# A four-layer convolution kernel: layer 3's forward transform on four PSUM banks, its mode sums in PSUM, layer 1's input sums on GpSimd

**Profiler page.** The page is one execution under the profiler, slowest core; times in us unless marked ns, Lnnn a source line. Parts: engine busy times, 40 slices in busy tenths (PEclk is TensorE's granted clock), DMA queues, the critical chain, the costliest instruction groups (busy, mean ns, idle before and its releaser), DMA issues.

```text
span 2493.9 us, 180885 instructions
## 1 busy us (share of the span) xinstructions
PE 2343.2 (94%) x80492; PEld 1555.1 (62%) x80492; DVE 1847.5 (74%) x3315; ACT 1629.6 (65%) x2941; POOL 285.1 (11%) x199
## 2 busy tenths in 40 slices
PE   4999899999999999999999999999999988999765
PEld 2556566666666667666666676666566656675455
DVE  6658787877777777677777767676798778867658
ACT  3667677777777777777777777777777752212340
POOL 0100021111000000010000000000132002223112
PEclk9999999999999999999999999999999989999888
DMA  6889989987888888778888888987777750100213
GB/s 205 246 260 298 259 272 304 306 271 218 246 256 259 268 260 264 220 220 248 258 262 268 264 250 234 254 239 219 210 211 211 217 183 4 60 4 2 77 44 137
DMA packets 164743, 529.41 MB, mean 212 GB/s; under 512 B 40400, under 2 KB 41228, under 8 KB 163728
## 3 DMA queue, kind: packets, MB, share of 16 engines
q1 hardware_dynamic: 164400, 527.68, 71.0%
q0 software_dynamic: 224, 0.06, 0.0%
HBM read 459.79 MB, written 67.78 MB: 212 GB/s over the span
## 4 chain that ended last, share of the span: by engine, by line
PE 85%; DVE 7%; DMA 3%; issue 2%; SPq 2%; ACT 1%; DVEq 0%; ACTq 0%
PE pc L1561 26%; PE pc L1546 17%; PE py L1590 9%; PE pn L1577 8%; PE pw L1577 5%; PE pc L1673 4%; PE pw L1548 4%; PE pn L1548 4%; PE pc L1689 3%; PE py L1673 2%; DMA patch<-planes_d 2%; SPq L484 1%; DMA X<-xt 1%; DVE R L1449 1%; DVE mhl L1085 1%
## 5 line engine op out<-in xcount | busy, mean ns | idle before, releaser
L1561 PE MATMUL pc<-patch,fwx 64*32 64x512 f16 x24576 | 854.9, 380 | 17.7 <-DMA patch<-planes_d 11.7
L1079 DVE TENSOR_TENSOR sqr<-sqr,sqi 128x512 f32<-128x512 f32 x768 | 486.2, 688 | 434.5 <-ACT sqi L800 420.0
L1546 PE MATMUL pc<-patch,fwx 64*32 64x512 f16 x12288 | 724.5, 378 | 5.6 <-DMA patch<-planes_x 5.5
L1087 DVE TENSOR_TENSOR mhl<-mag,mhl 128x512 f16<-128x512 f32 x768 | 621.7, 810 | 26.3
L1561 PEld LDWEIGHTS pc<-patch,fwx 64*32 64x32 f16 x24576 | 452.4, 92 | 254.7 <-issue 36.6
L1546 PEld LDWEIGHTS pc<-patch,fwx 64*32 64x32 f16 x12288 | 400.1, 92 | 216.8 <-issue 52.5
L808 ACT ACTIVATE mag<-sqr 128x512 f32<-128x512 f32 x768 | 458.3, 631 | 17.5 <-DVE sqr L1079 17.4
L1577 PE MATMUL pn<-patch,fwx 64*32 64x512 f16 x6144 | 437.0, 383 | 0.9 <-issue 0.9
L1577 PE MATMUL pw<-patch,fwx 64*32 64x512 f16 x6144 | 437.0, 383 | 0.0
L1548 PE MATMUL pn<-patch,fwx 64*32 64x512 f16 x6144 | 387.8, 379 | 0.0
L1548 PE MATMUL pw<-patch,fwx 64*32 64x512 f16 x6144 | 386.4, 377 | 0.0
(11 more groups left out here) (220 smaller groups left out, 2254.7 us busy)
## 6 DMA issues: line engine op xcount, KB each, us to landing
patch<-planes_x SPq DMA_DIRECT2D x1024, 136.2 KB, 4.2
patch<-planes_d SPq DMA_DIRECT2D x1024, 136.2 KB, 2.7
patch<-planes_d SPq DMA_DIRECT2D x256, 545.0 KB, 5.5
planes_d<-HL SPq DMA_DIRECT2D x12, 714.0 KB, 6.9
out<-X SPq DMA_DIRECT2D x32, 256.0 KB, 2.8
X<-xt SPq DMA_DIRECT2D x24, 256.0 KB, 6.2
planes_d<-HL SPq DMA_DIRECT2D x16, 374.0 KB, 6.2
planes_x<-HL SPq DMA_DIRECT2D x6, 714.0 KB, 7.3
```

Source lines behind the costliest of these rows:

```text
L1079: nc.vector.tensor_tensor(sqr[:, p, :], sqr[:, p, :], sqi[:, p, :], ALU.add).then_inc(power_done, 1)
L1087: ins = nc.vector.tensor_tensor(mhl[:, par, 1, ORDER[i], :], mag[:, ORDER[i], :], mhl[:, par, 0, ORDER[i], :], ALU.subtract)
L1546: nc.tensor.matmul(quadrant(re_bank[ri], half, img), fwx[rows, buf, wt, 4 + 2 * kt + ri, :], moving, start=first, stop=kt == wt == 1)
L1561: last = nc.tensor.matmul(quadrant(bank, half, img), fwx[64 * t:64 * t + 64, buf, wt, 2 * kt + ri, :], window(buf, img, t, half, h, 4 * kt ...
```

**Timings so far.**

| | us |
|---|---|
| median of 3 runs | 2493.43 (2490.78 to 2499.3) |
| profiled execution, its own time | 2495.82 |
| span of the profile | 2493.9 |
| TensorE busy | 2343.2 (94%) |
| VectorE busy | 1847.5 (74%) |
| ScalarE busy | 1629.6 (65%) |
| GpSimd busy | 285.1 (11%) |
| layer 3, from the first transposition to the end of the forward transform | 2339.3 to about 2420.7 |
| GpSimd's low part of image 1 (7.44) starts, its borders end | 2083.96, 2099.17 |

**Task.**

```python
def reference(x, L0_conv_filters, L0_conv_w1, L0_conv_b1, L1_conv_weight, L2_conv_w1, L2_conv_b1, L2_conv_w2,
              L2_conv_b2, L3_conv_weights1):
    # 24 complex 15x15 filters for each channel, their magnitude, a 768 -> 32 mix, a norm over each image
    x = x + _L0_conv_ref(_gn(x), L0_conv_filters, L0_conv_w1, L0_conv_b1)
    # a 5x5 convolution of reflected borders, written there with FFTs
    x = x + _L1_conv_ref(_gn(x), L1_conv_weight)
    # a depthwise 3x3 convolution, its filters made from the pooled input
    x = x + _L2_conv_ref(_gn(x), L2_conv_w1, L2_conv_b1, L2_conv_w2, L2_conv_b2)
    x = x + _L3_conv_ref(_gn(x), L3_conv_weights1)
    return x

def _L3_conv_ref(x, weights1):
    x_ht = dht(x)                                       # discrete Hartley transform over both axes
    res = compl_mul2d(x_ht[:, :, :m1, :m2], weights1)   # 16x16 modes, a 32x32 channel mix for each
    out_ht = jnp.zeros((B, Co, S1, S2), dtype=x.dtype).at[:, :, :m1, :m2].set(res)
    return dht(out_ht)
```

**Modification.**

`x1` leaves VectorE: GpSimd adds the original input to images 2 and 3, 16 operations of 512 columns, in program order after the sums of images 0 and 1 and before all low parts; VectorE keeps the statistics (`in_stats`) at the places where it had the sums. In layer 3's forward the transposed tiles go to four banks in turn (two of `py`, two of `pc`), `xT` has four slots and `xhl` three, the column transform keeps two banks of `pc` instead of four, and TensorE transposes two tiles ahead instead of one. The orders of ScalarE and VectorE in a group change with it. `R` becomes a part of `pw` in PSUM, and the reductions of images 2 and 3 move ahead among the splits of rows and the final additions.

```diff
 ACT_TILES = (0, 1, 3)
+XSLOTS = 3
 BLOCKS = 4
...
         XX = sb("XX", [P, 2, B, 2, C], F32, s3)
-        R = sb("R", [P, 2, B, C], F32, s3)
         RH = sb("RH", [P, 2, 2, B * C], F16, s3)
...
         xg = sb("xg", [P, B, CHUNK], F32, s4)
-        xhl = sb("xhl", [P, 2, 2, B, CHUNK], F16, s4)
-        xT = sb("xT", [P, 2, 2 * B * P], F16, s4)
+        xhl = sb("xhl", [P, XSLOTS, 2, B, CHUNK], F16, s4)
+        xT = sb("xT", [P, 4, 2 * B * P], F16, s4)
         Z = sb("Z", [P, 2, 2, CHUNK], F16, s4)
...
         py16 = py[:, :, :].bitcast(F16)
+        pc16 = pc[:, 2:4, :].bitcast(F16)
+        turned = [py16[:, 0, :], py16[:, 1, :], pc16[:, 0, :], pc16[:, 1, :]]
...
+            for b in range(2, B):
+                gp.wait_ge(xn_in[b % 2], 16 * (NCH + 1))
+                gp.wait_ge(in_done, b - 1)
+                for i in range(NCH):
+                    part = slice(i * CHUNK, (i + 1) * CHUNK)
+                    xb = X[:, b * NPIX:(b + 1) * NPIX][:, part]
+                    nc.gpsimd.tensor_tensor(xb, xb, xin[b % 2][:, part], ALU.add).then_inc(x1_done, 1)
             for k in range(2 * B):
...
-                if b == 0 and q >= 2:
-                    act.wait_ge(xT_done, 4 * (q - 1))
-                nc.scalar.activation(xhl[:, q % 2, 0, b, :], X[:, b * NPIX + q * CHUNK:b * NPIX + (q + 1) * CHUNK],
+                if b == 0 and q >= XSLOTS:
+                    act.wait_ge(xT_done, 4 * (q - XSLOTS + 1))
+                nc.scalar.activation(xhl[:, q % XSLOTS, 0, b, :], X[:, b * NPIX + q * CHUNK:b * NPIX + (q + 1) * CHUNK],
                                      ACT.Identity, bias=shift[:, b:b + 1], scale=rstd[:, b:b + 1]).then_inc(xg_hi, 1)
...
                     act.wait_ge(row_group, q - 1)
-                nc.scalar.activation(Z[:, q % 2, 0, :], pc[:, q % 4, :], ACT.Identity).then_inc(z_hi, 1)
+                nc.scalar.activation(Z[:, q % 2, 0, :], pc[:, q % 2, :], ACT.Identity).then_inc(z_hi, 1)
...
                     act.wait_ge(xT_done, t + 1)
-                    if t >= 2:
-                        act.wait_ge(col_tile, t - 1)
-                    nc.scalar.activation(xT[:, t % 2, :], py16[:, t % 2, :], ACT.Identity).then_inc(xT_act, 1)
+                    if t >= 4:
+                        act.wait_ge(col_tile, t - 3)
+                    nc.scalar.activation(xT[:, t % 4, :], turned[t % 4], ACT.Identity).then_inc(xT_act, 1)
+                    if q + 1 < GROUPS and n < 2:
+                        high_chunk(q + 1, n)
                     if n == 0 and q >= 1:
                         columns_high(q - 1)
-                    if q + 1 < GROUPS:
-                        high_chunk(q + 1, n)
-                if q + 1 < GROUPS:
-                    high_chunk(q + 1, B - 1)
+                    if q + 1 < GROUPS and n == 1:
+                        high_chunk(q + 1, 2)
+                        high_chunk(q + 1, 3)
             columns_high(GROUPS - 1)
...
-            def x1(b, i):
-
-                if i == 0:
-                    ve.wait_ge(xn_in[b % 2], 16 * (NCH + 1))
-                    ve.wait_ge(in_done, b - 1)
-                part = slice(i * CHUNK, (i + 1) * CHUNK)
-                xb = X[:, b * NPIX:(b + 1) * NPIX][:, part]
-                nc.vector.tensor_tensor(xb, xb, xin[b % 2][:, part], ALU.add).then_inc(x1_done, 1)
-                if i > 0:
-                    in_stats(b, i - 1)
-
             def in_stats(b, i):
...
                     if k == 1:
-                        x1(3, i)
+                        in_stats(3, i)
                     if k == 2 * B - 2 and i % 2 == 1:
...
                         evict(0, i, i + 1)
-                        x1(2, 2 * i - 8)
-                        x1(2, 2 * i - 7)
-                    in_stats(2, NCH - 1)
+                        in_stats(2, 2 * i - 8)
+                        in_stats(2, 2 * i - 7)
                     tile_stats(0, NCH - 1)
...
                 last = tile_stats(k, NCH - 1)
-                if k == 1:
-                    in_stats(3, NCH - 1)
                 if JOBS[k][0] == 2:
...
-            def low_chunks(q, b0):
-
+            def normal_chunks(q, b0):
+
+                if q > 0:
+                    ve.wait_ge(xg_ready, 4 * (q - 1) + b0 + 2)
                 for b in range(b0, b0 + 2):
...
                         rstd[:, b:b + 1], shift[:, b:b + 1], ALU.mult, ALU.add)
-                link(last)
-                for b in range(b0, b0 + 2):
-                    ve.wait_ge(xg_hi, 4 * q + b + 1)
-                    nc.vector.tensor_tensor(xhl[:, q % 2, 1, b, :], xg[:, b, :], xhl[:, q % 2, 0, b, :],
-                                            ALU.subtract).then_inc(xg_ready, 1)
+                return last
+
+            def low_chunk(q, b):
+
+                ve.wait_ge(xg_hi, 4 * q + b + 1)
+                nc.vector.tensor_tensor(xhl[:, q % XSLOTS, 1, b, :], xg[:, b, :], xhl[:, q % XSLOTS, 0, b, :],
+                                        ALU.subtract).then_inc(xg_ready, 1)
...
                 ve.wait_ge(z_hi, q + 1)
-                nc.vector.tensor_tensor(Z[:, q % 2, 1, :], pc[:, q % 4, :], Z[:, q % 2, 0, :],
+                nc.vector.tensor_tensor(Z[:, q % 2, 1, :], pc[:, q % 2, :], Z[:, q % 2, 0, :],
                                         ALU.subtract).then_inc(z_lo, 1)
-            low_chunks(0, 0)
-            low_chunks(0, 2)
+            def turned_tile(q):
+
+                t = 4 * q + 2
+                ve.wait_ge(xT_done, t + 1)
+                if t >= 4:
+                    ve.wait_ge(col_tile, t - 3)
+                nc.vector.tensor_copy(xT[:, t % 4, :], turned[t % 4]).then_inc(xT_dve, 1)
+
+            for b0 in (0, 2):
+                link(normal_chunks(0, b0))
+                low_chunk(0, b0)
+                low_chunk(0, b0 + 1)
             for q in range(GROUPS):
                 if q + 1 < GROUPS:
-                    low_chunks(q + 1, 0)
+                    normal_chunks(q + 1, 0)
+                    link(normal_chunks(q + 1, 2))
+                    low_chunk(q + 1, 0)
                 if q >= 1:
                     columns_low(q - 1)
-                t = 4 * q + 2
-                ve.wait_ge(xT_done, t + 1)
-                ve.wait_ge(col_tile, t - 1)
-                nc.vector.tensor_copy(xT[:, t % 2, :], py16[:, t % 2, :]).then_inc(xT_dve, 1)
-                if q + 1 < GROUPS:
-                    low_chunks(q + 1, 2)
+                turned_tile(q)
+                for b in range(1, B):
+                    if q + 1 < GROUPS:
+                        low_chunk(q + 1, b)
             columns_low(GROUPS - 1)
...
+
+            R = pw[:, 0:2 * B * C].rearrange("p (k b o) -> p k b o", k=2, b=B)
+
             def reduce_modes(b, kt):
...
                     reduce_modes(b, kt)
-            for p in range(2):
-                rows_low(p, 0)
-                rows_low(p, 1)
-                for g in range(BLOCKS):
-                    add(16 * p + 4 * g)
-                    if g + 2 < BLOCKS:
-                        rows_low(p, g + 2)
-                    if p == 0 and g < 3:
-                        for b, kt in (((2, 0), (2, 1)), ((3, 0), ), ((3, 1), ))[g]:
-                            reduce_modes(b, kt)
+            reduce_modes(2, 0)
+            rows_low(0, 0)
+            reduce_modes(2, 1)
+            rows_low(0, 1)
+            add(0)
+            rows_low(0, 2)
+            reduce_modes(3, 0)
+            add(4)
+            rows_low(0, 3)
+            reduce_modes(3, 1)
+            add(8)
+            add(12)
+            rows_low(1, 0)
+            rows_low(1, 1)
+            for g in range(BLOCKS):
+                add(16 + 4 * g)
+                if g + 2 < BLOCKS:
+                    rows_low(1, g + 2)
...
                 pe.wait_ge(xg_ready, 4 * (t // 4 + 1))
-                if t >= 2:
-                    column_data(t - 2)
+                if t >= 4:
+                    column_data(t - 4)
                 pixels = slice(t % 4 * P, (t % 4 + 1) * P)
                 for i in range(2 * B):
-                    last = nc.tensor.transpose(py16[:, t % 2, i * P:(i + 1) * P],
-                                               xhl[:, t // 4 % 2, i // B, i % B, pixels], ident16)
+                    last = nc.tensor.transpose(turned[t % 4][:, i * P:(i + 1) * P],
+                                               xhl[:, t // 4 % XSLOTS, i // B, i % B, pixels], ident16)
                 last.then_inc(xT_done, 1)
...
                 column_data(t)
-                if t % 4 == 0 and q >= 4:
-                    pe.wait_ge(z_lo, q - 3)
-                data = xT[:, t % 2, :].rearrange("p (h b g c) -> p h b g c", h=2, b=B, g=4)
+                if t % 4 == 0 and q >= 2:
+                    pe.wait_ge(z_lo, q - 1)
+                data = xT[:, t % 4, :].rearrange("p (h b g c) -> p h b g c", h=2, b=B, g=4)
                 for e in range(2):
...
                         for j in range(4):
```

(7 more changed lines are left out.)

**Estimate beforehand.** Prediction: layer 1's chain through border and sum waits, layer 3's forward through banks and slots, and slow subtractions behind it bound the kernel; 7 + 20 + 10 = 37 us off 2493.4 gives 2456 us, range 2443 to 2472.

**Outcome.** The edit saved 1.5% of the run time.

| | before | after |
|---|---|---|
| median us | 2492.81 (2490.78 to 2499.3, 4 runs) | 2462.32 (2460.44 to 2467.51, 4 runs) |
| profiled execution, its own time | 2495.82 | 2460.77 |
| span | 2493.9 | 2458.0 |

The changed kernel is faster: the ratio to the kernel before is 0.9854, with a 95% interval of 0.9825 to 0.9883. The medians are 30.5 us apart, the two profiled spans 35.9 us, so single traces tell the total no better than to some 5 us.

A forecast was written before the change was run, and what follows sets the result against it.

The forecast's parts named there:

- 7 us in layer 1: Layer 1: moving the 16 input sums from VectorE to GpSimd was to save a net 7 us.
- 20 in layer 3's forward transform: Layer 3's forward transform: four banks and three slots were to save 20 us over seven to eight groups.
- 10 behind it: Mode sums behind the forward transform: 8 us from two shorter subtractions and 2 us from earlier reductions.
- 7.5 us a group: Layer 3's forward: a group takes its fullest engine's need, about 6.5 us, plus one leftover handover, instead of 10.34 us.
- two banks and two slots make the engines wait in turn: Layer 3's forward: no engine is full; two banks and two slots make them wait in turn, 10.34 us a group.
- 8 us for two subtractions: Mode sums: with R in PSUM two subtractions of 4.40 us beside GpSimd's products shrink to some 0.2 us, -8 us.
- 2 us for the earlier reductions: Mode sums: earlier reductions fill VectorE's wait for the first rows, another -2 us, as VectorE bounds the end.
- 8 us for VectorE's sum: Layer 1: the 16 sums leave VectorE, so its long one of 7.86 us goes, saving about 8 us.
- 3 us for VectorE's lighter load: Layer 1: VectorE's work per pair of tiles falls below TensorE's, saving 3 us more.
- 1 to 5 us: Layer 1: GpSimd's sums precede image 1's low part, so TensorE's idle time grows by 1 to 5 us.

**Why the prediction was right, and which steps missed.**

The prediction was 2456 us, 37 us off, with a range of 2443 to 2472; the median is 2462.32, 30.5 us off. Direction and range hold. It was a sum of three terms, 7 us in layer 1, 20 in layer 3's forward transform and 10 behind it, and it gave a cause to each.

- **The main cause: the order of the work in layer 3's forward transform.** The prediction gave this stage 20 us, by 7.5 us a group of 512 columns instead of 10.34. It measured 23.2 us and 6.67 us. The size was nearly right, but the cause that the prediction put ahead of it, that two banks and two slots make the engines wait in turn, was wrong. With the four banks, the deeper buffers and the further look-ahead alone the kernel was not faster (ratio 1.0005, 0.9993 to 1.0016, 10.24 us a group over six groups where the kernel before took 10.21). With the new order of ScalarE and VectorE alone, on the old two banks and two slots, it was 1.0% faster (0.9898, 0.987 to 0.9927), its groups took 6.91 us and the forward transform 59.5 us instead of 81.4. The storage adds 1.3 us on top of that, in one trace of each.
- **How the order did it.** The first transposition of a group needs the high and low halves of all four images. Before, ScalarE made the last two high halves behind its last copy of the old group. VectorE made the second image's low half ahead of its own copy, waited 2.1 us there for ScalarE, and so started the copy 0.8 us after the tile was ready; two float32 forms came behind the copy, and then the last two low halves. Both paths were late by nearly the same: with ScalarE's order alone a group took 10.25 us, with VectorE's alone 9.97, with both 6.91. Undoing one late path only uncovers the other. The page before could have told this: the engines had 6.0 and 5.7 us of work in 10, so neither was full, and the chain went through high part, low half and copy one after the other.
- **The granted clock is a part of the gain.** In the forward transform TensorE's granted clock was 0.84 before and 1.00 after. The eight matmuls of the transposition that starts a group took 1.03 us at the lower of its two levels (1.2 GHz) and 0.62 us at 2.4 GHz. With the old order a group took 10.26 us at a granted clock of 0.83, and its neighbour in the same trace 8.95 us at 0.98. So of the 3.4 us a group that the new order saved, about 1.4 came with the clock, and 2.0, from 8.95 to 6.91, are handovers that left the chain.
- **The estimate of 7.5 us a group came near by luck.** It was about 6.5 us of work of the fullest engine and 1 us for a handover. The 6.5 is close to TensorE's 6.61 us in 10, at a granted clock of 0.84; the same 152 matmuls kept it busy for 6.95 us of a group before and for 5.41 after. The waits that it was left with came to 1.3 us a group, and ScalarE, with 6.1 us, is now the fullest engine. The prediction left the clock out.
- **Mode sums.** The prediction's 8 us for two subtractions that shrink from 4.40 to about 0.2 us measured 7.7: with the sums in PSUM alone the tail went from 69.1 to 61.4 us. Its 2 us for the earlier reductions match the 2.3 us that are left to the whole change's 59.1, but that order was not run alone. With both inputs in SBUF, the 64-column subtraction started 0.2 us after GpSimd's product and ended with it, 4.40 us later; once GpSimd was done it took 0.23 us with the same inputs, and with one input in PSUM it took 0.22 us beside the same product. The Trainium skill, "SBUF — State Buffer", section "Who interferes with whom", says that a VectorE instruction with two SBUF inputs contends with a GpSimd instruction that reads SBUF, and calls the ports that the two share an exclusive lock; the trace agrees, with 4.40 us beside GpSimd and 0.23 without it.
- **Layer 1 was mis-sized: the step that failed is the net of 7 us.** The prediction gave 8 us for VectorE's sum that no longer waits for GpSimd and 3 us for VectorE's lighter load, less 1 to 5 us (its own start times give 1 to 4) by which TensorE's wait for the borders of image 1 grows. The sum of 7.9 us did vanish, but it had cost TensorE a wait of 3.6 us, and a later one of 1.3 us went as well: 4.9 us, not 8 and 3. Against that, GpSimd's sums ran at 1.25 us instead of 1.15, and TensorE's wait for the borders went from 7.8 to 12.0 us. In all, TensorE's idle time in layer 1 fell from 18.6 us to 17.9, and to 18.2 with the sums moved alone. That kernel measured 0.9995 (0.9978 to 1.0012), and its layers 1 and 2 were 1.8 us shorter. That they are 6.1 us shorter with the whole change is for the most part clock: TensorE was busy for 174.5 us with the matmuls of layer 1 that had taken 181.4, at a granted clock of 0.95 and 0.92, and kernels with these layers unchanged ran from 0.92 to 0.96.

That the total came within 7 us of the forecast is partly luck too: the forward transform gave 3 us more than its term and layer 1 at least 4 less. Run alone, the parts measure 21.9, 7.7 and 1.8 us in their stages.

What stays open: whether layer 1's part is 0 or 3 us, since the stage scatters by 6.7 us between traces of the same code; what the new order of reductions and additions gives alone; and how it would have been with GpSimd's sums of image 3 behind the low part of image 1, which was not tried.

**What to carry to other kernels.**

When no engine is full in a loop over engines, follow the chain through one period and list each engine's instructions in their order on it: here VectorE's queue held back a copy whose tile was ready behind a low half that was not, and more banks and slots did not change that, while a new order of the same instructions gave 3.4 us of 10.3, some 1.4 of them through the clock that TensorE got back. Look for the second path that ends close to the first, as reordering one engine alone gave 0.1 and 0.4 us. When a small VectorE operation with both inputs in SBUF takes as long as GpSimd's instruction beside it, suspect that it waits for that one: here putting one of its inputs into PSUM ended the wait. And a long instruction is worth only the wait that it causes: the sum of 7.9 us cost TensorE 3.6, and moving it to GpSimd, in front of something that TensorE waits for, cost 4.2.

**What the runs showed of the hardware beyond the expected.**

- A VectorE reduction of 128x2048 float32 from SBUF, which has one input there, takes 2.3 us (2.27 to 2.29 in all eight of the kernel before), beside GpSimd's products of the same size and after them alike, while the subtraction of 64 columns with two inputs was held up for 4.2 us (4.40 less 0.22). The Trainium skill, "SBUF — State Buffer", section "Who interferes with whom", says that reductions never contend with GpSimd on this chip, and the trace agrees with those 2.3 us.
- GpSimd's addition of 512 float32 columns took 1.3 us in layer 1, one every 1.25 us, and 1.6 us in layer 0, on images 0 and 1 (why they differ was not tested), and its product of 2048 columns 4.5 us. The Trainium skill, "GPSIMD Engine Reference", section "3.1 Elementwise — side-by-side cycle accounting", gives 4497 ns for a float32 addition of 2048, and the product of that size agrees with its 4.5 us.
- Idle time of TensorE was paid twice. With the storage alone it idled 3.8 us before two of three regular groups and 2.8 before the third, at a granted clock of 0.83; a transposition that started a group after 3.8 us took 1.03 us, after 2.8 us 0.62. The length of the idle time alone does not tell which: the kernel before took 1.03 us after 1.7. With both orders it idled 1.3 us before each regular group, at 1.00 and 0.62 us. With the old order on the old storage the same group took 8.95 us near the full clock and 10.26 at 0.83.
